# A vision tower layer in float32: every engine written out step by step, with the stages interleaved at new distances

**Profile.** How to read it: one execution, slowest core, us unless ns; L and a number is a source line. 1 busy time by engine, 2 the same in 40 slices (tenths; PEclk the granted TensorE clock), 3 DMA queues, 4 the chain that set the end, 5 groups by cost and what they waited for, 6 DMA issues and landing times.

```text
span 411.7 us, 10922 instructions
## 1 busy us (share of the span) xinstructions
PE 382.2 (93%) x3275; PEld 342.8 (83%) x3276; DVE 173.4 (42%) x598; ACT 159.5 (39%) x583; POOL 193.8 (47%) x325
## 2 busy tenths in 40 slices
PE   4899999999998999989999999997999999999990
PEld 3788878877886788889999999996998999999980
DVE  3565866677667765343322337332111112111210
ACT  1121232232323223345554573434444545455530
POOL 1768877577757656353212202770133334433443
PEclk9999999999999865555999999999999999999997
DMA  8734376645652221353000000734666677577610
GB/s 271 243 107 128 87 222 185 196 140 160 188 155 55 65 54 40 96 145 98 2 2 0 2 2 15 246 122 98 160 166 168 161 160 184 153 169 161 181 29 0
DMA packets 40010, 49.56 MB, mean 120 GB/s; under 512 B 10218, under 2 KB 31735, under 8 KB 39975
## 3 DMA queue, kind: packets, MB, share of 16 engines
q1 hardware_dynamic: 34951, 43.39, 36.5%
q0 software_dynamic: 5024, 5.72, 7.2%
HBM read 39.83 MB, written 10.27 MB: 122 GB/s over the span
## 4 chain that ended last, share of the span: by engine, by line
PE 47%; DMA 22%; issue 11%; POOL 6%; DVE 6%; POOLq 1%; SPq 0%; ACT 0%; DVEq 0%; ACTq 0%
DMA out<-ARENA,ID 20%; PE score_banks L535 6%; PE bank L475 6%; PE score_banks L612 6%; PE bank L552 5%; POOL packed_tokens L1297 3%; PE bank L503 3%; PE bank L601 3%; PE bank L586 3%; PE bank L595 2%; PE score_banks L595 2%; PE bank L504 2%; PE bank L520 2%; PE bank L587 2%; PE bank L480 1%
## 5 line engine op out<-in xcount | busy, mean ns | idle before, releaser
L612 PE MATMUL score_banks<-W,ARENA 128*128 (+1 forms) x516 | 94.8, 334 | 0.0
L612 PEld LDWEIGHTS score_banks<-W,ARENA 128*128 128x128 f32 x516 | 82.8, 190 | 3.9
L1313 POOL DMA_INDIRECT out<-ARENA,ID x25 | 39.4, 1575 | 75.7 <-DMA out<-ARENA,ID 62.7
L475 PE MATMUL bank<-ARENA 128*128 128x192 f32 x216 | 41.3, 343 | 6.1 <-DMA ARENA<-in_conv_w 5.3
L475 PEld LDWEIGHTS bank<-ARENA 128*128 128x128 f32 x216 | 36.4, 198 | 7.0 <-DMA ARENA<-in_conv_w 4.9
L1192 POOL TENSOR_TENSOR VS<-V,R 108x384 f32<-108x384 f32 x32 | 26.9, 840 | 29.0 <-DVE R L896 28.5
L1155 DVE TENSOR_TENSOR ARENA<-score_banks,B 128x192 f32<-128x192 f32 x25 | 8.9, 358 | 74.1 <-PE score_banks L612 71.9
L730 ACT ACTIVATE RINGS<-RINGS 108x288 f32<-108x288 f32 x32 | 14.2, 443 | 61.1 <-DVE RINGS L886 46.6
L778 ACT ACTIVATE ARENA<-bank,B1R 128x128 f32<-128x128 f32 x75 | 22.1, 365 | 39.6 <-PE score_banks L601 36.5
L535 PEld LDWEIGHTS score_banks<-QK,RINGS 48*108 48x108 f32 x512 | 30.2, 190 | 6.1 <-issue 6.0
L1183 POOL TENSOR_TENSOR RINGS<-QK,GM 128x216 f32<-128x216 f32 x64 | 33.7, 549 | 0.6 <-ACT QK L751 0.6
(11 more groups left out here) (154 smaller groups left out, 825.7 us busy)
## 6 DMA issues: line engine op xcount, KB each, us to landing
W1R<-in_w SPq DMA_DIRECT2D x25, 384.0 KB
ARENA<-in_patches SPq DMA_DIRECT2D x18, 384.0 KB, 4.2
V<-v_rows SPq DMA_DIRECT2D x96, 54.0 KB
W<-in_w SPq DMA_DIRECT2D x9, 576.0 KB, 4.2
W1R<-in_w_rest SPq DMA_DIRECT2D x50, 96.0 KB
packed_tokens<-RINGS POOLq DMA_DIRECT2D x1, 2425.0 KB, 13.7
ARENA<-packed_tokens SPq DMA_DIRECT2D x25, 97.0 KB, 2.7
v_rows<-ARENA SPq DMA_DIRECT2D x18, 96.0 KB, 3.3
```

What stands on the lines that cost most here:

```text
L475: last = pe.matmul(bank[0][:, 0:D], PT[par][:, c * P:c * P + P], CW[:, c * D:c * D + D], start=c == 0, stop=c == KC - 1)
L612: last = pe.matmul(bank[6 + par][:, 0:D], HT[par][:, c * P:c * P + P], W2[:, bass.ds((expert * FC + c) * D, D)], start=c == 0, stop=c == F ...
L1313: pool.indirect_dma_start(out, bass.IndirectOffsetOnAxis(ap=ID[par][:, 0:1], axis=0), YR[par], None, bounds_check=TOKENS - 1, oob_is_err=F ...
```

**Timings so far.**

- time, median of 3 runs: 416.79 us (416.03 to 421.33)
- span of the profiled execution: 411.7 us
- TensorE matmul busy: 382.2 us (93%)
- TensorE weight load busy: 342.8 us (83%)
- VectorE busy: 173.4 us (42%)
- ScalarE busy: 159.5 us (39%)
- GpSimd busy: 193.8 us (47%)
- DMA: 49.56 MB, mean 120 GB/s

**Reference program.**

```
h = conv(x) + pos                                  # 16x16 patches, 768 -> 192
x1 = layernorm(h)
q, k = layernorm(x1 @ Wq.T) * gq, layernorm(x1 @ Wk.T + bk) * gk
v = x1 @ Wv.T + bv
attn = softmax(scores(q, k) * hd**-0.5, axis=-2)   # 36 x 36 for each of 12 heads
h = h + (attn @ v) @ Wo.T + bo + x1
x2 = layernorm(h)
route_prob = softmax(x2 @ Ws + bs);  p, route = max, argmax
expert_e(x2) = gelu(x2 @ W1[e] + b1[e]) @ W2[e] + b2[e]     # 192 -> 768 -> 192
h = h + where(route == 0, expert_0, p * expert_route + (1 - p) * expert_0)
```

**Patch.**

- Attention takes four images in one go (one score tile of two banks, instead of two tiles for two images each); the maxima, the shifted scores, the exponentials, the sums and the scaled values are worked out on tiles twice as wide. The shifted scores are written where the exponentials go. The matmuls keep their shapes and their number.
- Every engine is written out, with no hardware loops, and one table of steps holds for all: patches from step 0, scores from step 6, the output projection from step 8, routing from step 10, the common expert from step 18, its first four down projections in the step of their up projection. The last tile is routed in step 27; the ranks are counted at the end of step 28.
- In the order of TensorE the first two groups are transposed ahead of the last common down projection. Groups are worked in pairs: both up projections, then the two down projections of the pair before. Buffers of groups (rows, weights, hidden, results) are rings of four instead of two.
- A group's addition to the output no longer waits for the addition before it; the copy of its row numbers is gone, and so is the copy of the second norm's rows.
- The zeros in the scattered rows' place in DRAM are written at step 9. The router's bias is added by VectorE instead of a row of the matmul; a constant row for the output projection's bias sits in the q and k tiles, and the copy of the attention output ahead of that projection is gone.

The diff, cut to its core (lines of VectorE, ScalarE and SyncE follow the same table of steps):

```diff
-STEP_IMAGES = 2
...
-PAIR_STEPS = STEPS // 2
-SPREAD_LAG, SCORE_LAG, WEIGH_LAG = 6, 7, 8
-
-MIXER_START = TILES + 2
-PATCH_END = WEIGH_LAG + PAIR_STEPS
-STEP_TOKENS = STEP_IMAGES * SEQ
...
+FOUR = 4
+FOURS = IMAGES // FOUR
+FT = FOUR * SEQ
 K3 = TRIPLE * SEQ
+MB = 2 * FOUR
+NP = 2 * MB
+NS = NP * SEQ
+NK = 2 * FOUR * K3
+
+
+XT_AT, PROJECT_AT, QKT_AT = 1, 2, 3
+SPREAD_AT, SCORE_AT, WEIGH_AT = 5, 6, 7
+WO_AT, XN2_AT, ROUTE_AT = 8, 9, 10
+UP_AT = 18
+
+LATE_DOWN = 4
+ROUTED = ROUTE_AT + TILES - 1
+RANKS_AT = ROUTED + 1
+STEPS = UP_AT + TILES + 1
+B1_AT = 10
+ZERO_AT = 9
+RING = 4
...
+def down_at(s):
+
+    k = at_step(s, UP_AT, LATE_DOWN)
+    return k if k is not None else (s - UP_AT - 1 if LATE_DOWN <= s - UP_AT - 1 < TILES else None)
...
+            def common_up(t):
+                if t == 0:
+                    pe.wait_ge(common_w_in, 16 * 4)
+                    pe.wait_ge(qk_normed, UP_AT - PROJECT_AT)
+                    pe.wait_ge(b1_ready, 1)
+                elif t <= LATE_DOWN:
+                    pe.wait_ge(y_used, t)
+                pe.wait_ge(taken, TURNED["y", t])
+                up_wide(t, xn2_turned(t), W1, up_banks, t - 1 if t >= 1 else None)
+                up_rest(xn2_turned(t), W1, up_banks)
+
+            def common_down(t):
+                if t < LATE_DOWN:
+                    to = half(up_banks, 0)
                 else:
+                    to = half(score_banks, t % 2)
+                    pe.wait_ge(s_shifted, FOURS)
+                    if t - 2 >= LATE_DOWN:
+                        pe.wait_ge(y_used, t - 1)
+                down(t, HT[t % 2], 0, to)
...
+            for s in range(STEPS):
+                kc, kx, kp, kq = (at_step(s, a, TILES) for a in (0, XT_AT, PROJECT_AT, QKT_AT))
+                ks, kv = at_step(s, SCORE_AT, FOURS), at_step(s, WEIGH_AT, FOURS)
+                kw, ky, kr, ku = (at_step(s, a, TILES) for a in (WO_AT, XN2_AT, ROUTE_AT, UP_AT))
+                kd = down_at(s)
+                if kc is not None:
+                    conv(kc)
+                if kr is not None:
+                    route(kr)
+                if kx is not None:
+                    transpose_xn(kx)
+                if kp is not None:
+                    project(kp)
+                if kq is not None:
+                    transpose_qk(kq)
                 if kw is not None:
+                    project_o(kw)
+                if s == B1_AT:
                     pe.wait_ge(b1_in, 16)
+                    pe.transpose(half(up_banks, 0)[:, 0:EXPERTS * FC], B1[0:EXPERTS * FC, :],
                                  ident[0:EXPERTS * FC, 0:EXPERTS * FC]).then_inc(b1_turned, 1)
+                if ku is not None:
+                    common_up(ku)
+                if ks is not None:
+                    scores(ks)
+                if kv is not None:
+                    weigh_v(kv)
+                if ky is not None:
+                    transpose_xn2(ky)
+                if s == STEPS - 1:
+                    for n in range(2):
+                        transpose_group(n)
+                if kd is not None:
+                    common_down(kd)
+                if s == RANKS_AT:
+                    count_ranks()
+
+            pe.wait_ge(groups_ready, 1)
+            pe.wait_ge(expert_w_in, 16 * EXPERTS)
+
+            def group_up(ns):
+                for n in ns:
+                    pe.wait_ge(w1_in[n % RING], 48 * (n // RING + 1))
                     pe.wait_ge(ffn_xt, n + 1)
+                    if n == 1:
+                        pe.wait_ge(y_used, TILES)
+                    up_wide(TILES + n, XTF[n % RING], W1R[n % RING], group_banks(n), TILES + n - 2 if n != 1 else None)
+                for n in ns:
+                    up_rest(XTF[n % RING], W1R[n % RING], group_banks(n))
+
+            def group_down(n):
+                expert = pe.value_load(GROUP_EXPERT[0:1, n:n + 1], min_val=0, max_val=EXPERTS - 1)
+                if n >= 2:
+                    pe.wait_ge(y_used, TILES + n - 1)
+                down(TILES + n, HTR[n % RING], expert, qk_bank if n % 2 else conv_bank)
+
+            for n0 in range(0, GROUPS, 2):
+                pair = range(n0, min(n0 + 2, GROUPS))
+                for n in range(n0 + 2, min(n0 + 4, GROUPS)):
+                    transpose_group(n)
+                group_up(pair)
+                if n0 >= 2:
+                    for n in (n0 - 2, n0 - 1):
+                        group_down(n)
+            for n in range(GROUPS - 2 + GROUPS % 2, GROUPS):
+                group_down(n)
...
-                pool.wait_ge(y_scaled, n + 1)
-                if kh >= 1:
-                    pool.wait_ge(y_added[1 - par], 16 * (half + par))
-                ride(pool)
-                pool.indirect_dma_start(out, bass.IndirectOffsetOnAxis(ap=ID[par][:, 0:1], axis=0), YR[par], None,
-                                        bounds_check=TOKENS - 1, oob_is_err=False,
-                                        compute_op=ALU.add).then_inc(y_added[par], 16)
 
             pool.wait_ge(slot_rows_in, 16)
             for ring4 in range(4):
                 pool.wait_ge(out_stored[ring4], 16 * len(range(ring4, TILES, 4)))
-            two_by_two(pool, group_step, (0,), GROUPS)
+            for n in range(GROUPS):
+                pool.wait_ge(y_scaled, n + 1)
+                ride(pool)
+                pool.indirect_dma_start(out, bass.IndirectOffsetOnAxis(ap=SLOT_ROWS[:, 2 * n + 1:2 * n + 2].bitcast(I32), axis=0),
+                                        YR[n % RING], None, bounds_check=TOKENS - 1, oob_is_err=False,
+                                        compute_op=ALU.add).then_inc(y_added[n % RING], 16)
```

More of the change, by code:

```diff
@@ L83, with at_step, done_by, tiles_for @@
 NCONST = _at
-def tile_at(i, k):
-    return 2 * i + k, k % 2, i + k // 2
+def at_step(s, first, count):
+    return s - first if 0 <= s - first < count else None
+def done_by(s, first, count):
+    return max(0, min(s - first + 1, count))
+def tiles_for(q):
+    return -(-(q + 1) * FT // P)
+def fours_for(t):
+    return -(-(t + 1) * P // FT)
+def down_at(s):
+    k = at_step(s, UP_AT, LATE_DOWN)
+    return k if k is not None else (s - UP_AT - 1 if LATE_DOWN <= s - UP_AT - 1 < TILES else None)
+TURNED = {}
+for _s in range(STEPS):
+    for _kind, _first in (("x", XT_AT), ("qk", QKT_AT), ("y", XN2_AT)):
+        if at_step(_s, _first, TILES) is not None:
+            TURNED[_kind, _s - _first] = len(TURNED) + 1
 def vit_kernel(nc, patches, conv_w, conv_b, pos, w_qkv, w_o, gq, gk, w_router, w1, w1_rest, w2, b2, consts, ids, out):
@@ L126, in vit_kernel @@
         SLOT_ROWS = sb("SLOT_ROWS", 2 * GROUPS)
-        ID = [sb(f"ID{i}", 1, I32) for i in range(2)]
         GROUP_EXPERT = sb("GROUP_EXPERT", GROUPS, I32)
+        XN2 = sb("XN2", TILES * ROW)
+        XN2T = sb("XN2T", TILES * 2 * P)
+        HT = [sb(f"HT{i}", DFF) for i in range(2)]
+        RT = sb("RT", 7 * TE)
+        ZERO = sb("ZERO", ROW)
         def const(name, rows=P):
@@ L305, in ride @@
             e.sem_inc(waited, 1)
[L307 to L339, removed]
         block = ctx.enter_context(nc.Block())
@@ new lines, in load_down, with load_gains @@
+            def load_down(e, landed):
+                cols = slice(e * FC * D, (e + 1) * FC * D)
+                sp.dma_start(W2[:, cols], w2[:, cols]).then_inc(landed, 16)
+            def load_gains():
+                sp.wait_ge(cleared, CLEARED)
+                for j, g in enumerate((gq, gk)):
+                    for t in range(TRIPLES):
+                        b, c = t % 2, t // 2
+                        sp.dma_start(GAIN[b * DB:b * DB + TW, 2 * j + c:2 * j + c + 1], g[t * TW:(t + 1) * TW]).then_inc(gains_in, 16)
@@ L433, in store_base @@
+                if ke == 0:
+                    load_up(W1, 0, common_w_in)
+                    load_down(0, common_w_in)
+                elif ke is not None:
+                    load_down(ke, expert_w_in)
+                if ke == EXPERTS - 1:
+                    sp.dma_start(B2[:], b2).then_inc(expert_w_in, 16)
             def store_base(t):
@@ new lines, in transpose_xn, with transpose_qk @@
+            def transpose_xn(t):
+                if t == 0:
+                    pe.wait_ge(consts_in, 16)
+                pe.wait_ge(xn_ready, t + 1)
+                turn_bank_free("x", t)
+                transpose_tile(XN[t % 2], turn_bank).then_inc(turned, 1)
+            def transpose_qk(t):
+                pe.wait_ge(qk_normed, t + 1)
+                turn_bank_free("qk", t)
+                for j in range(4):
+                    last = pe.transpose(turn_bank[:, j * P:j * P + P], QKN[t % 2][:, j * P:j * P + P], ident)
+                last.then_inc(turned, 1)
@@ L510, in project @@
-                pe.matmul(bank[3][:, 0:D], x[0:DB + 1, P:2 * P], WQKV[1][0:DB + 1, 2 * D:3 * D], start=False, stop=True).then_inc(v_done, 1)
-                projected[0] = t + 1
-            def transpose_qk(i, k):
-                t, par, half = tile_at(i, k)
```

(172 more changed lines are left out.)

988 lines of the change are left out of this document (342 added, 646 removed).

**After the run.** The edit saved 3.7% of the run time.

The changed kernel takes 403.79 us (median of 4 runs, 402.23 to 404.05), the kernel before 418.35 us in the runs taken by then (416.03 to 421.33). The ratio is 0.9628, with a 95% interval of 0.9557 to 0.9700: faster by 3.7%. The forecast of 388 us had the direction right, but the time lies outside its range of 379 to 400 us.

What follows compares the result with a forecast made beforehand. TensorE was taken to bound the kernel nearly everywhere; 411.7 - 25.8 (clock) - 3 (waits) - 3.5 (tail) + 4.5 (hole) = 384 us of span, plus 5 gives 389 us; likeliest 388 us, range 379 to 400.

Steps and rivals of the forecast that it cites:

- the stretch behind the patches: After the patches run out, attention and mixer go on alone: TensorE idle 3.45 of 60 us, clock averaging 0.60.
- About 3 us of waits: In the thin stretch after the patches: filling it removes about 3 us of TensorE waits, besides the clock gain.
- 24 us of clock: Those 60 us hold only 36 us of work at full clock; filling them removes 24 us, plus 1.8 us of clock.
- full speed throughout: The clock was expected to stay at full speed, since it does in both kinds of steady step.
- The length of a combined step: About 9.7 us of TensorE: a patch step, and a mixer step less 4.35 us of common expert.
- neither VectorE nor GpSimd sets its length: In a combined step VectorE and GpSimd each need about 7 us, against about 9.7 us of TensorE.
- The forecast's way to the other side: Chains between engines set ten combined steps at 13 us, not 9.7: 33 us lost, 421 us; chance of slower 0.03.
- wider attention operations save nothing on the path: In combined steps, TensorE and not VectorE or GpSimd sets the length, so wider attention operations gain nothing.
- The hole ahead of the groups: Ranks to first group's transpose: seven common tiles left, about 31 of 36.1 us; hole 5 us instead of 0.5, costing 4.5.
- The tail: Last two additions start 3.7 us apart, the second behind the first; without that wait, 3.5 us less.
- Span and time: Adds 5 us between span and time, taking 384 us of span to 389 us.

**Why the prediction was wrong in size and right in direction.**

- **The main cause of the gain, as forecast.** The prediction said that the time to be won is the stretch behind the patches where TensorE is idle in part and its clock averages 0.60, and that putting the mixer beside the patches and the common expert beside the last attention fills it. Ahead of the first group of routed rows the mean clock rose from 0.91 to 0.98, about 20 us of clock, and that part of the kernel became 16.4 us shorter. With only those distances put back to what they were, the changed kernel took 438.47 us instead of 403.79, with 80 us at a clock of 0.55. So the distances are worth 34.7 us in the new kernel. That is more than its whole gain of 14.6 us, because with the old distances the new kernel is slower than the old one; what makes it so ahead of the groups is not shown.
- **The step that failed: the groups were priced at nothing.** The sum was 384 us of span; 401.9 us were measured. Of the 18 us between them, 10.5 lie in the groups. The sum had no term between the first group's transpose and the last matmul, and there the changed kernel took 129.7 us against 119.2. The change worked the groups in pairs, but SyncE still asked for each group's rows behind weights that wait for an older up projection to end. TensorE waited 10.9 us for rows there, all of odd groups, where the kernel before waited 2.1 us, and the mean clock was 0.95, which is some 6 us more; the pairs gave 4.7 us of it back. With the row loads alone moved ahead of the weights, that stretch took 114.8 us and the kernel 389.52 us, 14.3 us less. The main cause of the shortfall is that order. That 389.52 lies near the forecast of 388 us is in part luck: the 7.9 us that the forecast missed ahead of the groups (below) are offset by the pairs (4.7 us) and by 3 us too many between span and time.
- **Pairs by themselves pay.** The forecast gave them nothing. With the pairs alone undone, on a kernel with that wait repaired and the ranks one step sooner, the time went from 384.40 to 389.00 us: 4.6 us, which the row waits hid. The two kernels ran on different chips, but their traces show the same in the groups alone (112.96 and 117.36 us, both at full clock).
- **The waits ahead of the groups.** 7.9 us of the 18 are missing here: the forecast was 24.3 us less up to the first group's transpose, 16.4 were measured. About 3 us of waits were to go with the thin stretch. From 140 to 200 us TensorE was idle for 3.6 us where it had been idle for 3.45, and up to the first group's transpose for 21.8 us instead of 16.3. Also, the forecast's 24 us of clock were worked out on all of the 60 us, with the idle 3.45 us in them, so they and the 3 us of waits overlap by about 1 us.
- **The clock: right in kind, too hopeful in size.** The forecast was full speed throughout. From 140 to 160 us it averaged 0.74, which is 5.2 us lost. Why it fell there is open. Taking away a wait of TensorE for VectorE removed the wait, but the clock fell all the same, in one place while TensorE was busy for each whole microsecond and in another behind a wait of 1.52 us. The Trainium skill, in "TensorE: Matmul & The Clock Gate", section "What's actually happening", says that a hardware block sets the clock by how busy TensorE has been. The trace agrees behind the hole at 261 us (0.44 us busy in 3, then 0.50 of the clock). The dip at 125 us, in the kernel without that wait, does not show it, as TensorE's rows fill each microsecond around it.
- **The length of a combined step (a tile of patches, four images of attention and a tile of the mixer): right by luck.** 9.7 us forecast, 9.82 measured. But the forecast that neither VectorE nor GpSimd sets its length was wrong. TensorE had 9.14 us of work and waited 0.68 us for VectorE, which works its list in order and reached the router's logits late. With routing moved behind the output projection, the step took 8.63 us. The forecast's way to the other side, steps of 13 us set by chains between the engines, did not come. That wider attention operations save nothing on the path is not shown, as no run put attention back to two images.
- **The hole ahead of the groups.** 5 us forecast, 3.55 measured, but its second part, the half clock behind it, had no term. With the ranks counted one step sooner, on top of the moved row loads, the kernel gained 5.1 us (389.52 to 384.40), although it had waited only 4.6.
- **The tail.** 3.5 us forecast for additions that no longer wait for each other, 3.9 measured.
- **Span and time.** The forecast added 5 us to come from one to the other. The two differ by some 1.8 us in every execution for which both are known. The profiled execution of the kernel before was simply a short one (a span of 411.7 us, the others 412.6 to 421.5). This error hid 3 us of the others.

**What to carry to other kernels.**

Two loads on one queue are one list: when the consumer's order is changed (pairs, deeper rings), go through the queue's list and ask of each load what the entry ahead of it waits for. Price each hole on TensorE with the clock that it costs behind it, and each thin stretch by its granted clock, before any instruction is counted. And sum a forecast by stretches, the ones that are "unchanged" too: the missed term was in one of them.

**What the runs showed of the hardware that was not expected.**

TensorE's clock fell to 0.50 of full speed, its lower level, with matmuls in every microsecond around it (busy 1.00 of 1.00 us at 124 to 127 us, with routing moved behind the output projection; the ends of matmuls are modelled in the trace), and it was back at 1.00 at 129 us. In the same kernel the four executions differed by 10 us (376.38 to 386.44), two at mean clocks of 0.970 and 0.973 and two at 0.949; where the longer ones lost their clock is not shown. The order of the same matmuls has a price: two groups took 9.14 us one by one and 8.75 us in pairs. In pairs TensorE goes from one kind of matmul to another four times for two groups instead of seven, which makes about 0.13 us for each of the three changes saved, an estimate from these two figures.
